# SiLU in an attention block's first linear layer by one tanh and one fused VectorE step

## The chip, the cores and the metric

The kernel runs on one core of a Trainium2 chip. The time is device microseconds (us) of one execution, the median of the runs shown. Engines are named as in the profile: PE (TensorE, with PEld for its weight loads), DVE (VectorE), ACT (ScalarE), POOL (GpSimd), SP (SyncE, which only issues transfers here). They run their own instruction streams and meet at semaphores.

## The reference

A pre-norm transformer block in float32 on 32 sequences of 256 tokens with 128 features: layer norm, a small two-layer network with SiLU between the layers, attention with 16 heads of 64 and a window mask, an output projection with a residual, then a second layer norm and a feed-forward part with exact GELU and a residual.

```python
h = jax.nn.silu(x @ W1.T + b1) @ W2.T + b2
qkv = h @ Wg.T + bg
q, k, v = jnp.split(qkv, 3, axis=-1)
...
dots = jnp.einsum('bhid,bhjd->bhij', q, k) * HEAD_DIM ** (-0.5)
dots = jnp.where(j >= i + WINDOW, -jnp.inf, dots)
out = jnp.einsum('bhij,bhjd->bhid', softmax(dots), v)
```

SiLU is z · sigmoid(z), with z the output of the first linear layer plus its bias. It occurs only there, on 128 features x 8192 tokens. It is needed before q, k and v of a token can be computed.

## The kernel before

Work goes by **groups** of 512 tokens (two sequences): 16 groups, features on the 128 partitions, tokens along the free dimension. Every float32 product is made of three reduced-precision ones (helper `split_product`, L173 to L175): each operand is split into a high part (`_hi`, a rounded copy) and a low part (`_lo`, the difference).

A **prologue** (0 to about 33 us) prepares group 0 alone: layer norm, transposition (`tx`), first linear layer (`m1`), SiLU, second linear layer (`m2`), then the first k, q and v. Meanwhile POOL makes the low parts of the big weights (L349, 2048 and then 1024 columns; L357 and L360 for the late weights). PE runs matmuls that serve only to keep it active (`keep_warm`, L522), six of them between `m1` and `m2`.

Then come the groups, each of 16 **slots**, one per head and sequence (`group`, hand-written order on every engine; groups 1 to 14 are a loop). In a slot PE does the scores (L459), the attention values of three slots ago (L489), one q or k product, the transposes of the probabilities of two slots ago (L471), and by the table `TASK_B` one more task. Among those are the tasks for the next group: `tx` in slot 3, `m1` in slot 4, `m2` in slot 12. DVE does the row maxima (L817), the reciprocals of the row sums (L829), low parts (L788) and a copy of probabilities (L869); ACT the exponentials (L631) and high parts; POOL the softmax normalisation (`normalise`, four instructions at L298) and the parts of the attention output (L309, L312).

SiLU of the next group is laid into those slots. ACT makes e = exp(-z) out of PSUM in slot 4 (L652, tile `e1`). DVE makes z (L852) and 1 + e (L854) in slot 5, and reciprocals of 128 columns each in slots 6, 7 (two) and 8 (L861). POOL multiplies in slot 9 (L317) and makes `s_hi` and `s_lo` in slot 10 (L322, L324). For group 0, in the prologue, DVE does all of it: L852, L854, then for each half of 256 columns a reciprocal (L917) and a product (L919), with `s_hi` of the half by ACT (L705), and at last `s_lo` of both halves (L787). PE's `m2` waits for `s_ready`, which the second of these `s_lo` raises.

The last group makes no SiLU. A feed-forward stage of 16 steps (from about 1172 us on) ends the kernel, without SiLU.

Of the kernel before, what the change touches and what calls it, by code (L numbers as in the profile page):

```python
# [37 lines left out]
P = 128  # L38
# [27 lines left out]
def preln_block(nc, x, w1t, w2t, wgt, wot, fw1, fw2, biases, out):  # L66
    ctx = ExitStack()
    with ctx:
        def sb(name, shape, dt=F32):
            return ctx.enter_context(nc.sbuf_tensor(name, shape, dt))  # L70
# [4 lines left out]

        x_all = sb("x_all", [P, GROUPS * BLOCKS * DIM])
        bias = sb("bias", [P, N_BIAS])
        neg_b1 = sb("neg_b1", [P, 1])
        w_hi = sb("w_hi", [P, N_W], F32R)
        w_lo = sb("w_lo", [P, N_W], F32R)  # L80
        work = sb("work", [P, 12 * 512])
# [61 lines left out]
        tx_done, xnt_hi_ready, xnt_ready = sem("tx_done"), sem("xnt_hi_ready"), sem("xnt_ready")  # L143
        m1_done, e1_ready, z1_ready = sem("m1_done"), sem("e1_ready"), sem("z1_ready")

        silu_step, s_ready = sem("silu_step"), sem("s_ready")
        silu0_step, s0_hi_ready = sem("silu0_step"), sem("s0_hi_ready")
        m2_done, h_hi_ready, h_ready = sem("m2_done"), sem("h_hi_ready"), sem("h_ready")
        q_done, q_hi_ready, q_ready = sem("q_done"), sem("q_hi_ready"), sem("q_ready")
        k_done, k_hi_ready, k_ready = sem("k_done"), sem("k_hi_ready"), sem("k_ready")  # L150
# [63 lines left out]

        MOMENTS_AT, DEVIATIONS_AT, NORMAL_AT = 0, 1, 2
        F_MOMENTS_AT, F_DEVIATIONS_AT, F_NORMAL_AT = 5, 6, 7
        SILU_AT = {6: (0,), 7: (1, 2), 8: (3,)}
        SILU_START, SILU_PRODUCT, SILU_PARTS = 5, 9, 10

        def present(task, first, last):  # L220

# [45 lines left out]
        def _(pool):  # L267
# [44 lines left out]
                pool.tensor_tensor(o_lo[:, p, cols], o_f32[:, s % 2, :], o_hi[:, p, cols].bitcast(F32),  # L312
                                   ALU.subtract).then_inc(o_ready, 1)

            def silu_product(it):
                pool.wait_ge(silu_step, it * 4 - 1)
                pool.tensor_tensor(z1[:, :], z1[:, :], e1[:, :], ALU.mult).then_inc(silu_step, 1)  # L317

            def silu_parts(it):
                pool.wait_ge(silu_step, it * 4)  # L320
                pool.sem_inc(pool_passed, 1)
                pool.tensor_scalar(s_hi[:, :], z1[:, :], 1.0, 1.0, ALU.mult, ALU.mult).then_inc(silu_step, 1)  # L322
                pool.wait_ge(silu_step, it * 4 + 1)
                pool.tensor_tensor(s_lo[:, :], z1[:, :], s_hi[:, :].bitcast(F32),  # L324
                                   ALU.subtract).then_inc(s_ready, 1)

            def group(it, first=False, last=False):
                for s in range(SLOTS):
                    late = s == SILU_PARTS + 1
                    if not late and not (first and s < 4):  # L330
                        values_parts(it * SLOTS + s - 4, (s - 4) % SLOTS, it * PAIRS + s // 2 - 2, first)
                    if not (first and s == 0):
                        normalise(it * SLOTS + s - 1, (s - 1) % SLOTS)
                    if late:
                        values_parts(it * SLOTS + s - 4, (s - 4) % SLOTS, it * PAIRS + s // 2 - 2, first)
                    if s == SILU_PRODUCT and not last:
                        silu_product(it + 1)
                    if s == SILU_PARTS and not last:
                        silu_parts(it + 1)
                    if s == DEVIATIONS_AT:  # L340
                        inverse_deviations(it + 1, mv_ready, rstd_step, rstd_ready)
                    if s == F_DEVIATIONS_AT and last:
                        inverse_deviations(0, f_mv, f_rstd_step, f_rstd)
# [276 lines left out]
        def _(act):  # L620
# [14 lines left out]
            def evacuate(task, ps=None):  # L635
                kind, it, i = task
                ps = (qk_ps if kind in "qk" else misc) if ps is None else ps
                if kind == "q":
                    act.wait_ge(q_done, it * 8 + i + 1)
                    identity(q_hi[:, i % 2, :], ps[:, :], B_QKV + i).then_inc(q_hi_ready, 1)  # L640
                elif kind == "k":
                    act.wait_ge(k_done, it * 8 + i + 1)
                    identity(k_hi[:, i % 2, :], ps[:, :], B_QKV + PAIRS + i).then_inc(k_hi_ready, 1)
                elif kind == "v":
                    act.wait_ge(v_done, it * 8 + i + 1)
                    act.copy(v[:, i % 4, i // 4 * 512:i // 4 * 512 + 512], ps[:, :]).then_inc(v_ready, 1)  # L646
                elif kind == "tx":
                    act.wait_ge(tx_done, it + 1)
                    act.copy(xnt_hi[:, :], ps[:, :]).then_inc(xnt_hi_ready, 1)
                elif kind == "m1":  # L650
                    act.wait_ge(m1_done, it + 1)
                    act.activation(e1[:, :], ps[:, :], ACT.Exp, bias=neg_b1[:, 0:1], scale=-1.0).then_inc(  # L652
                        e1_ready, 1)
                elif kind == "m2":
                    act.wait_ge(m2_done, it + 1)
                    identity(h_hi[:, :], ps[:, :], B_2).then_inc(h_hi_ready, 1)
# [42 lines left out]
            act.wait_ge(w12_ready, 1)  # L699
            evacuate(("m1", 0, 0))  # L700
            act.copy(w_hi[:, W_V:W_O], w_raw[:, W_V:W_O]).then_inc(wg_hi_ready, 1)
            for half in range(2):
                cols = slice(half * SEQ, half * SEQ + SEQ)
                act.wait_ge(silu0_step, 2 * half + 2)
                act.copy(s_hi[:, cols], z1[:, cols]).then_inc(s0_hi_ready, 1)  # L705
            evacuate(("m2", 0, 0))
            evacuate(("k", 0, 0), FIRST_K_PS)
            evacuate(("q", 0, 0))
# [74 lines left out]
        def _(dve):  # L783
# [62 lines left out]
                    dve.wait_ge(ty_done, it + 1)  # L846
                    dve.tensor_tensor(x_group(it), misc[:, :], x_group(it), ALU.add).then_inc(x1_ready, 1)

            def silu_start(it):

                dve.wait_ge(e1_ready, it + 1)
                dve.tensor_scalar(z1[:, :], misc[:, :], bias[:, B_1:B_1 + 1], None,  # L852
                                  ALU.add).then_inc(z1_ready, 1)
                dve.tensor_scalar(e1[:, :], e1[:, :], 1.0, None, ALU.add).then_inc(silu_step, 1)  # L854

            def silu_reciprocal(it, n):

                a = e1[:, n * P:(n + 1) * P]
                if n == 0:
                    dve.wait_ge(silu_step, it * 4 - 2)  # L860
                last = dve.reciprocal(a, a)  # L861
                if n == BLOCKS - 1:
                    last.then_inc(silu_step, 1)

            def probs_t_out(g, s, first):
                dve.wait_ge(t_done, g * 2 + 2)
# [4 lines left out]
            def group(it, first=False, last=False):  # L871
                for s in range(SLOTS):
                    g = it * SLOTS + s
                    row_maxima(g, s, first)
                    if not (first and s == 0):
                        reciprocals(g - 1, (s - 1) % SLOTS)
                    kind, ahead, i = task_a(s)
                    if not (last and ahead):
                        evacuate((kind, it + ahead, i))
                    if not (first and s < 2):  # L880
                        probs_t_out(g - 2, (s - 2) % SLOTS, first)
                    b_task = TASK_B.get(s)
                    if present(b_task, first, last):
                        evacuate((b_task[0], it + b_task[1], b_task[2]))
                    following = 0 if last else it + 1
                    if s == MOMENTS_AT and not first:
                        if last:
                            dve.wait_ge(x1_ready, 2)
                        moments(following, it + 1, stats_done, mv_ready)
                    if s == NORMAL_AT + 1 and first:  # L890
                        dve.wait_ge(x_rest_in, 16)
                    if s == NORMAL_AT:
                        normal_x(following, it + 1, rstd_ready, xn_ready)
                    if s == F_MOMENTS_AT and last:
                        moments(1, 0, f_stats, f_mv)
                    if s == F_NORMAL_AT and last:
                        normal_x(1, 0, f_rstd, f_xn)
                    if s == SILU_START and not last:
                        silu_start(it + 1)
                    for n in SILU_AT.get(s, ()) if not last else ():  # L900
                        silu_reciprocal(it + 1, n)

            dve.wait_ge(x_in, 16)
            moments(0, 0, stats_done, mv_ready)
            normal_x(0, 0, rstd_ready, xn_ready)
            dve.wait_ge(bias_in, 16)
            dve.tensor_scalar(neg_b1[:, :], bias[:, B_1:B_1 + 1], -1.0, None, ALU.mult)
            dve.wait_ge(w12_in, 32)
            dve.tensor_copy(w_hi[:, W_1:W_G], w_raw[:, W_1:W_G]).then_inc(w12_hi_ready, 1)
            dve.wait_ge(w12_hi_ready, 1)  # L910
            low(w_lo[:, W_1:W_G], w_raw[:, W_1:W_G], w_hi[:, W_1:W_G]).then_inc(w12_ready, 1)
            evacuate(("tx", 0, 0))
            silu_start(0)
            dve.wait_ge(silu_step, 1)
            for half in range(2):
                cols = slice(half * SEQ, half * SEQ + SEQ)
                dve.reciprocal(e1[:, cols], e1[:, cols]).then_inc(silu0_step, 1)  # L917
                dve.wait_ge(silu0_step, 2 * half + 1)
                dve.tensor_tensor(z1[:, cols], z1[:, cols], e1[:, cols], ALU.mult).then_inc(silu0_step, 1)  # L919
            for half in range(2):  # L920
                cols = slice(half * SEQ, half * SEQ + SEQ)
                dve.wait_ge(s0_hi_ready, half + 1)
                last = low(s_lo[:, cols], z1[:, cols], s_hi[:, cols])
            last.then_inc(s_ready, 1)
            dve.wait_ge(x_1_in, 16)
            moments(1, 1, stats_done, mv_ready)
            evacuate(("m2", 0, 0))
# [88 lines left out]
```

## Time and profile before

| what | value |
|---|---|
| time, median of 3 runs | 1291.99 us (1291.91 to 1292.42) |
| profiled execution, its own time | 1289.1 us |
| span in that profile (first to last instruction) | 1287.3 us |
| PE busy | 1253.4 us, 97% |
| ACT busy | 1053.8 us, 82% |
| DVE busy | 1007.1 us, 78% |
| POOL busy | 876.7 us, 68% |
| mean granted TensorE clock | 0.995 |

The rows of the profile come from one execution. Its own time is 2.9 us below the median of the other runs; differences worked out within the trace are applied to both. A row of the timeline gives the start, the duration, the engine, the line, the operation, what is written and read, and how many instructions are merged in it; in brackets stands how long the engine was idle before it and what ended that. Instructions of one engine overlap slightly, so that starts differ by less than the durations.

### The profile page before, as it was taken

The page shows a single profiled execution, that of the slowest core. Times are in us where ns is not written, and L with a number is a line of the kernel's source. Part 1 is how long each engine was busy: PE and PEld are TensorE (multiplying, and loading weights), DVE is VectorE, ACT ScalarE, POOL GpSimd, SP SyncE. Part 2 cuts the span into 40 slices and gives each one's busy share as a digit, 9 for nine tenths or more (in the row PEclk, how much of TensorE's full clock was granted, in tenths as well). Part 3 has the DMA queues.
Part 4 walks back from the last instruction along what each step waited for, and adds up shares of the span by engine and source line. Part 5 has one row for each costly group of instructions (what it writes and reads, how often), then busy time and mean ns, then how long its engine had stood idle before and what let it go on. Part 6 is the DMA issues. An engine that isn't in the chain of part 4 may idle for free.

```text
span 1287.3 us, 33461 instructions
## 1 busy us (share of the span) xinstructions
PE 1253.4 (97%) x9460; PEld 922.8 (72%) x9460; DVE 1007.1 (78%) x3685; ACT 1053.8 (82%) x3159; POOL 876.7 (68%) x1692
## 2 busy tenths in 40 slices
PE   5999999999999999999999999999999999998998
PEld 2777777777777777777777777777777777775776
DVE  6877878787878778787878787787878787776996
ACT  2888888888888888888888888888888888886886
POOL 5576767667676767677676767676776767675563
PEclk8999999999999999999999999999999999999999
DMA  7000000000000000000000000000000000000111
GB/s 216 2 2 2 2 1 0 1 0 1 0 1 0 0 1 0 1 0 1 0 1 0 1 1 0 1 0 1 0 1 0 1 1 0 2 2 1 41 41 50
DMA packets 12419, 12.10 MB, mean 9 GB/s; under 512 B 544, under 2 KB 10016, under 8 KB 12192
## 3 DMA queue, kind: packets, MB, share of 16 engines
q1 hardware_dynamic: 12320, 11.16, 2.9%
q14 instruction: 83, 0.68, 0.2%
q8 instruction: 16, 0.26, 0.1%
HBM read 6.96 MB, written 4.19 MB: 9 GB/s over the span
## 4 chain that ended last, share of the span: by engine, by line
PE 89%; DVE 8%; issue 2%; ACT 0%; POOL 0%; DMA 0%; DVEq 0%; POOLq 0%; ACTq 0%
PE bank L489 18%; PE bank L459 18%; PE bank L471 17%; PE bank L173 14%; PE bank L175 10%; PE bank L174 10%; DVE xn L805 2%; DVE o_lo L787 1%; DVE stats L793 1%; DVE x_all L951 1%; PE bank L413 1%; DVE s_lo L787 1%; PE bank L435 1%; DVE xnt_lo L787 0%; DVE work L817 0%
## 5 line engine op out<-in xcount | busy, mean ns | idle before, releaser
L298 POOL TENSOR_SCALAR work<-work,inv_sum 128x192 f32<-128x192 f32 (+1 forms) x1024 | 446.3, 455 | 315.5 <-DVE inv_sum L829 315.4
L631 ACT ACTIVATE work<-work,neg_max 128x192 f32<-128x192 f32 (+1 forms) x1024 | 480.7, 475 | 0.0
L817 DVE CUSTOM_DVE_ANT_0 work<-bank,mask 128x192 f32<-128x192 f32 (+1 forms) x1024 | 335.6, 384 | 94.9 <-PE bank L459 75.4
L471 PE MATMUL bank<-ident,work 128*128 128x128 f32 x2048 | 265.2, 272 | 1.6 <-POOL work L298 1.4
L471 PEld LDWEIGHTS bank<-ident,work 128*128 128x128 f32 x2048 | 238.6, 140 | 37.7 <-POOL work L298 2.8
L489 PE MATMUL bank<-work,v 128*64 128x256 f32 (+1 forms) x2048 | 250.3, 365 | 7.6 <-issue 7.4
L312 POOL TENSOR_TENSOR o_lo<-o_f,o_hi 128x256 fp32r<-128x256 f32 x256 | 189.7, 741 | 21.3
L631 ACT ACTIVATION_READ_ACCUMULATOR work<-work,neg_max 128x1 f32 x1024 | 196.6, 192 | 0.0
L489 PEld LDWEIGHTS bank<-work,v 128*64 128x64 f32 x2048 | 126.2, 136 | 80.1 <-issue 11.9
L459 PE MATMUL bank<-k_hi,q_hi 64*128 64x192 f32 (+1 forms) x1024 | 168.5, 326 | 0.2 <-DVE row_max L817 0.2
L869 DVE COPY work<-bank 128x448 f32<-128x448 f32 x256 | 157.4, 615 | 1.8 <-PE bank L471 1.8
L459 PEld LDWEIGHTS bank<-k_hi,q_hi 64*128 64x128 f32 x1024 | 96.7, 185 | 83.9 <-issue 82.4
L646 ACT COPY v<-bank 128x512 f32<-128x512 f32 x128 | 75.2, 588 | 87.8 <-PE bank L175 87.8
L788 DVE SCALAR_TENSOR_TENSOR q_lo<-bank,bias,q_hi 128x512 fp32r<-128x512 f32 x128 | 95.7, 748 | 65.1 <-ACT q_hi L622 64.9
L622 ACT ACTIVATE o_f<-bank,bias 128x256 f32<-128x256 f32 x256 | 118.3, 462 | 31.3 <-PE bank L489 30.7
L459 PE MATMUL bank<-k_lo,q_hi 64*128 64x192 f32 (+1 forms) x1024 | 142.7, 275 | 0.0
L459 PE MATMUL bank<-k_hi,q_lo 64*128 64x192 f32 (+1 forms) x1024 | 142.7, 274 | 0.0
L788 DVE SCALAR_TENSOR_TENSOR k_lo<-bank,bias,k_hi 128x512 fp32r<-128x512 f32 x128 | 96.0, 750 | 58.6 <-ACT k_hi L622 57.5
L662 ACT COPY work<-bank 128x448 f32<-128x448 f32 x256 | 134.1, 524 | 1.7 <-PE bank L471 1.5
L173 PE MATMUL bank<-h_hi,w_hi 128*128 128x512 f32 x256 | 127.9, 500 | 0.3 <-DVE q_lo L788 0.2
L309 POOL TENSOR_SCALAR o_hi<-o_f 128x256 fp32r<-128x256 f32 x256 | 104.1, 406 | 6.1 <-ACT o_f L622 2.5
L622 ACT ACTIVATE k_hi<-bank,bias 128x512 fp32r<-128x512 f32 x128 | 87.2, 681 | 22.4 <-PE bank L175 22.4
(103 smaller groups left out, 2236.1 us busy)
## 6 DMA issues: line engine op xcount, KB each, us to landing
out<-x_all SPq DMA_DIRECT2D x16, 256.0 KB, 2.3
work<-in_wgt SPq DMA_DIRECT2D x1, 1536.0 KB, 6.6
x_all<-in_x SPq DMA_DIRECT2D x2, 256.0 KB, 4.9
late_raw<-in_wot SPq DMA_DIRECT2D x1, 512.0 KB, 7.7
late_raw<-in_fw SPq DMA_DIRECT2D x2, 256.0 KB, 7.8
work<-in_w1t SPq DMA_DIRECT2D x1, 64.0 KB, 2.5
work<-in_w2t SPq DMA_DIRECT2D x1, 64.0 KB, 2.9
bias<-in_biases SPq DMA_DIRECT2D x1, 16.0 KB, 2.6
```

The lines of the kernel that those rows point to most:

```text
L173: eng.matmul(out_ap, w[0], a[0], start=first, stop=False)
L298: last = pool.tensor_scalar(a, a, inv_sum[:, s % 4, 2 * hd + i:2 * hd + i + 1], 1.0, ALU.mult, ALU.mult)
L312: pool.tensor_tensor(o_lo[:, p, cols], o_f32[:, s % 2, :], o_hi[:, p, cols].bitcast(F32), ALU.subtract).then_inc(o_ready, 1)
L459: last = pe.matmul(s_ps[hd][:, M_OFF[i]:M_OFF[i] + KEYS[i]], q[head, p % 2, queries], k[head, p % 2, keys], start=n == 0, stop=n == 2)
L471: last = pe.transpose(t_ps[hd][:, SEQ * n + P * i:SEQ * n + P * (i + 1)], probs[:, s % 4, hd, SEQ * i + P * j:SEQ * i + P * (j + 1)], iden ...
L489: last = pe.matmul(dst, v[:, 2 * b + j, head:head + HEAD_DIM], src, start=j == 0, stop=j == 1)
L622: return act.activation(dst, src, ACT.Identity, bias=bias[:, col:col + 1])
L631: last = act.activation(a, a, ACT.Exp, bias=neg_max[:, s % 4, n:n + 1], scale=SCALE, accum_out=row_sum[:, s % 4, n:n + 1])
L662: act.copy(probs_t[:, s % 2, 0, PT_FROM:], t_ps[0][:, PT_FROM:]).then_inc(pt_ready[0], 1)
L788: return dve.scalar_tensor_tensor(out=dst, in0=src, scalar=bias[:, col:col + 1], in1=hi.bitcast(F32), op0=ALU.add, op1=ALU.subtract)
L817: last = dve.tensor_tensor_reduce(out=probs[:, s % 4, hd, SEQ * i:SEQ * i + KEYS[i]], in0=s_ps[hd][:, M_OFF[i]:M_OFF[i] + KEYS[i]], in1=ma ...
L869: dve.tensor_copy(probs_t[:, s % 2, 1, PT_FROM:], t_ps[1][:, PT_FROM:]).then_inc(pt_ready[1], 1)
```

## The change

e is replaced by t = tanh(z/2), made by the same ACT instruction with another function, scale and bias (`half_b1`, b1/2, in place of `neg_b1`). DVE makes z/2 in one instruction (`half_z`: add the bias, multiply by 0.5) and then (t + 1) · z/2 in one instruction of two SBUF inputs (`silu`). The addition, the reciprocals and POOL's product are gone. In the groups, `half_z` stands in slot 5 and `silu` in slot 6; POOL's parts stay in slot 10. In the prologue nothing is halved any more: one `silu`, one `s_hi`, one `s_lo` of 512 columns.

```diff
-                    act.activation(e1[:, :], ps[:, :], ACT.Exp, bias=neg_b1[:, 0:1], scale=-1.0).then_inc(
+                    act.activation(e1[:, :], ps[:, :], ACT.Tanh, bias=half_b1[:, 0:1], scale=0.5).then_inc(
                         e1_ready, 1)
...
-            for half in range(2):
-                cols = slice(half * SEQ, half * SEQ + SEQ)
-                act.wait_ge(silu0_step, 2 * half + 2)
-                act.copy(s_hi[:, cols], z1[:, cols]).then_inc(s0_hi_ready, 1)
+            act.wait_ge(silu_ready, 1)
+            act.copy(s_hi[:, :], z1[:, :]).then_inc(s_hi_ready, 1)
...
-            def silu_start(it):
+            def half_z(it):
 
                 dve.wait_ge(e1_ready, it + 1)
-                dve.tensor_scalar(z1[:, :], misc[:, :], bias[:, B_1:B_1 + 1], None,
-                                  ALU.add).then_inc(z1_ready, 1)
-                dve.tensor_scalar(e1[:, :], e1[:, :], 1.0, None, ALU.add).then_inc(silu_step, 1)
-
-            def silu_reciprocal(it, n):
-
-                a = e1[:, n * P:(n + 1) * P]
-                if n == 0:
-                    dve.wait_ge(silu_step, it * 4 - 2)
-                last = dve.reciprocal(a, a)
-                if n == BLOCKS - 1:
-                    last.then_inc(silu_step, 1)
+                dve.tensor_scalar(z1[:, :], misc[:, :], bias[:, B_1:B_1 + 1], 0.5, ALU.add,
+                                  ALU.mult).then_inc(z1_ready, 1)
+
+            def silu(it):
+
+                dve.wait_ge(z1_ready, it + 1)
+                dve.scalar_tensor_tensor(out=z1[:, :], in0=e1[:, :], scalar=1.0, in1=z1[:, :], op0=ALU.add,
+                                         op1=ALU.mult).then_inc(silu_ready, 1)
...
-            silu_start(0)
-            dve.wait_ge(silu_step, 1)
-            for half in range(2):
-                cols = slice(half * SEQ, half * SEQ + SEQ)
-                dve.reciprocal(e1[:, cols], e1[:, cols]).then_inc(silu0_step, 1)
-                dve.wait_ge(silu0_step, 2 * half + 1)
-                dve.tensor_tensor(z1[:, cols], z1[:, cols], e1[:, cols], ALU.mult).then_inc(silu0_step, 1)
-            for half in range(2):
-                cols = slice(half * SEQ, half * SEQ + SEQ)
-                dve.wait_ge(s0_hi_ready, half + 1)
-                last = low(s_lo[:, cols], z1[:, cols], s_hi[:, cols])
-            last.then_inc(s_ready, 1)
+            half_z(0)
+            silu(0)
+            dve.wait_ge(s_hi_ready, 1)
+            low(s_lo[:, :], z1[:, :], s_hi[:, :]).then_inc(s_ready, 1)
```

On DVE, in the prologue between the transposed input's low part and the statistics of group 1's input, this stands before (line, operation, out<-in, size, and the semaphores waited for; `z` and `e` are the tiles z1 and e1):

```order
L787 TENSOR_TENSOR xnt_lo<-bank,xnt_hi 128x512 [waits xnt_hi_ready]
L852 TENSOR_SCALAR z<-bank,bias 128x512 [waits e1_ready]
L854 TENSOR_SCALAR e<-e 128x512
L917 RECIPROCAL e<-e 128x256 [waits silu_step]
L919 TENSOR_TENSOR z<-z,e 128x256 [waits silu0_step]
L917 RECIPROCAL e<-e 128x256
L919 TENSOR_TENSOR z<-z,e 128x256 [waits silu0_step]
L787 TENSOR_TENSOR s_lo<-z,s_hi 128x256 [waits s0_hi_ready] x2
L793 BN_STATS stats<-x_all 128x6 [waits x_1_in]
```

And this in the changed kernel:

```order
L777 TENSOR_TENSOR xnt_lo<-bank,xnt_hi 128x512 [waits xnt_hi_ready]
L842 TENSOR_SCALAR z<-bank,bias 128x512 [waits e1_ready]
L848 SCALAR_TENSOR_TENSOR z<-e,z 128x512 [waits z1_ready]
L777 TENSOR_TENSOR s_lo<-z,s_hi 128x512 [waits s_hi_ready]
L783 BN_STATS stats<-x_all 128x6 [waits x_1_in]
```

Eight instructions have become three; each of the two new ones waits for the one before it.

On ACT, the changed kernel's stream from its start to `h_hi` reads as follows; it has one more table load further on, ahead of the first GELU, and no other, as the kernel before:

```order
L686 ACT_TABLE_LOAD
L686 ACTIVATE table_probe<-minus_half 128x4 [waits consts_ready]
L641 CAST xnt_hi<-bank 128x512 [waits tx_done,bias_in]
L690 CAST w_hi<-work 128x2048 [waits wg_in]
L644 ACTIVATE e<-bank,half_b 128x512 [waits m1_done,w12_ready]
L693 CAST w_hi<-work 128x1024
L695 CAST s_hi<-z 128x512 [waits silu_ready]
L614 ACTIVATE h_hi<-bank,bias 128x512 [waits m2_done]
```

The tanh (L644) stands where the exponential stood, with no table load around it.

## Rows read from the trace of the kernel before

**Rows 1.** Busy time by stretch: A:B length, engine busy (instructions), granted clock, DMA.
```profile
0.00:33.30 33.30, 18.62 (x45) 9.30 (x45) 21.06 (x35) 9.52 (x13) 16.98 (x17) 0.85 0.68 209
...
574.87:645.88 71.01, 70.63 (x560) 52.14 (x560) 55.84 (x214) 59.80 (x189) 50.13 (x102) 1.00 0.00 1
```

**Rows 2.** Waits between 103 and 1160 us: total, times, longest.
```profile
PEld bank L459 <- DVE q_lo L788: 0.7, 2, 0.4
```

**Rows 3.** Timeline of the prologue, PE and ACT.
```profile
0.74 1.28 ACT L694 ACT_TABLE_LOAD   x1 [0.74 <-PEq L1009]
...
10.47 0.47 PE L173 MATMUL bank<-xnt_hi,w_hi 128*128 128x512 f32 x1 [0.69 <-DVE xnt_lo L787]
...
11.25 5.31 PE L522 MATMUL bank<-x_all,ident 128*128 128x512 f32 x12
...
11.51 0.69 ACT L652 ACTIVATE e<-bank,neg_b 128x512 f32<-128x512 f32 x1
...
26.35 0.80 PE L173 MATMUL bank<-s_hi,w_hi 128*128 128x512 f32 x1 [9.79 <-DVE s_lo L787]
...
28.04 0.69 ACT L622 ACTIVATE h_hi<-bank,bias 128x512 fp32r<-128x512 f32 x1 [6.28 <-PE bank L175]
...
29.66 0.47 PE L173 MATMUL bank<-h_hi,w_hi 128*128 128x512 f32 x1
```

**Rows 4.** Timeline of the prologue, DVE alone.
```profile
12.23 0.75 DVE L852 TENSOR_SCALAR z<-bank,bias 128x512 f32<-128x512 f32 x1 [1.90 <-ACT e L652]
12.90 3.39 DVE L854 TENSOR_SCALAR e<-e 128x512 f32<-128x512 f32 x1
16.32 1.75 DVE L917 RECIPROCAL e<-e 128x256 f32<-128x256 f32 x1
18.11 0.66 DVE L919 TENSOR_TENSOR z<-z,e 128x256 f32<-128x256 f32 x1
...
20.46 0.87 DVE L919 TENSOR_TENSOR z<-z,e 128x256 f32<-128x256 f32 x1
21.25 4.71 DVE L787 TENSOR_TENSOR s_lo<-z,s_hi 128x256 fp32r<-128x256 f32 x1
```

**Rows 5.** POOL: L349's two instructions (min/median/max ns), timeline, and the chain's first normalisation.
```profile
L349 POOL TENSOR_TENSOR w_lo<-work,w_hi x2: 2532/3526/4519, 11.5 to 16.0; 128x2048 fp32r<-128x2048 f32 x1, 128x1024 fp32r<-128x1024 f32 x1
...
19.16 1.90 POOL L357 TENSOR_SCALAR w_hi<-late_raw 128x2048 fp32r<-128x2048 f32 x1
21.14 4.54 POOL L360 TENSOR_TENSOR w_lo<-late_raw,w_hi 128x2048 fp32r<-128x2048 f32 x1
...
39.47 1.35 POOL work L298 x3
```

**Rows 6.** One tile's or line's instructions over the whole run: shortest/median/longest ns.
```profile
L733 ACT CAST o_hi<-z x16: 609/620/622, 1174.4 to 1274.4; 128x512 fp32r<-128x512 f32 x16
...
L788 DVE SCALAR_TENSOR_TENSOR q_lo<-bank,bias,q_hi x128: 719/751/756, 32.0 to 1145.5; 128x512 fp32r<-128x512 f32 x128
```

**Rows 7.** Granted clock (after the busy times), by stretch, around the prologue's idle PE.
```profile
19.00:19.10 0.10, 0.00 (x0) 0.53 0.89 246
...
29.20:29.30 0.10, 0.10 (x1) 0.78 0.00 0
```

**Rows 8.** Groups of instructions by shape, 33 to 1160 us: busy us, mean ns.
```profile
L861 DVE RECIPROCAL e<-e 128x128 f32<-128x128 f32 x60 | 54.6, 931 | 0.0
...
L317 POOL TENSOR_TENSOR z<-z,e 128x512 f32<-128x512 f32 x15 | 19.3, 1287 | 0.0
```

**Rows 9.** Timeline of one loop group, slots 5 to 7, DVE, POOL and PE.
```profile
623.98 0.80 DVE L854 TENSOR_SCALAR e<-e 128x512 f32<-128x512 f32 x1
...
623.76 0.73 POOL L312 TENSOR_TENSOR o_lo<-o_f,o_hi 128x256 fp32r<-128x256 f32 x1
626.51 1.74 POOL L298 TENSOR_SCALAR work<-work,inv_sum 128x192 f32<-128x192 f32 x4 [2.02 <-DVE inv_sum L829]
...
629.62 1.03 PE L471 MATMUL bank<-ident,work 128*128 128x128 f32 x8
```

More of the change, by code:

```diff
@@ L77, in preln_block @@
         bias = sb("bias", [P, N_BIAS])
-        neg_b1 = sb("neg_b1", [P, 1])
+        half_b1 = sb("half_b1", [P, 1])
         w_hi = sb("w_hi", [P, N_W], F32R)
@@ L144, in preln_block @@
         m1_done, e1_ready, z1_ready = sem("m1_done"), sem("e1_ready"), sem("z1_ready")
-        silu_step, s_ready = sem("silu_step"), sem("s_ready")
-        silu0_step, s0_hi_ready = sem("silu0_step"), sem("s0_hi_ready")
+        silu_ready, s_hi_ready, s_ready = sem("silu_ready"), sem("s_hi_ready"), sem("s_ready")
         m2_done, h_hi_ready, h_ready = sem("m2_done"), sem("h_hi_ready"), sem("h_ready")
@@ L216, in preln_block @@
         F_MOMENTS_AT, F_DEVIATIONS_AT, F_NORMAL_AT = 5, 6, 7
-        SILU_AT = {6: (0,), 7: (1, 2), 8: (3,)}
-        SILU_START, SILU_PRODUCT, SILU_PARTS = 5, 9, 10
+        SILU_START, SILU_AT, SILU_PARTS = 5, 6, 10
         def present(task, first, last):
@@ L313, in values_parts @@
                                    ALU.subtract).then_inc(o_ready, 1)
-            def silu_product(it):
-                pool.wait_ge(silu_step, it * 4 - 1)
-                pool.tensor_tensor(z1[:, :], z1[:, :], e1[:, :], ALU.mult).then_inc(silu_step, 1)
             def silu_parts(it):
-                pool.wait_ge(silu_step, it * 4)
+                pool.wait_ge(silu_ready, it + 1)
                 pool.sem_inc(pool_passed, 1)
-                pool.tensor_scalar(s_hi[:, :], z1[:, :], 1.0, 1.0, ALU.mult, ALU.mult).then_inc(silu_step, 1)
-                pool.wait_ge(silu_step, it * 4 + 1)
+                pool.tensor_scalar(s_hi[:, :], z1[:, :], 1.0, 1.0, ALU.mult, ALU.mult).then_inc(s_hi_ready, 1)
+                pool.wait_ge(s_hi_ready, it + 1)
                 pool.tensor_tensor(s_lo[:, :], z1[:, :], s_hi[:, :].bitcast(F32),
@@ L335, in group @@
                         values_parts(it * SLOTS + s - 4, (s - 4) % SLOTS, it * PAIRS + s // 2 - 2, first)
-                    if s == SILU_PRODUCT and not last:
-                        silu_product(it + 1)
                     if s == SILU_PARTS and not last:
@@ L898, in group @@
                     if s == SILU_START and not last:
-                        silu_start(it + 1)
-                    for n in SILU_AT.get(s, ()) if not last else ():
-                        silu_reciprocal(it + 1, n)
+                        half_z(it + 1)
+                    if s == SILU_AT and not last:
+                        silu(it + 1)
             dve.wait_ge(x_in, 16)
@@ L906, in _ @@
             dve.wait_ge(bias_in, 16)
-            dve.tensor_scalar(neg_b1[:, :], bias[:, B_1:B_1 + 1], -1.0, None, ALU.mult)
+            dve.tensor_scalar(half_b1[:, :], bias[:, B_1:B_1 + 1], 0.5, None, ALU.mult)
             dve.wait_ge(w12_in, 32)
```

## The prediction

> **What bounds the kernel now.** I read the busy time by stretch first. It splits the kernel into two regimes [rows 1]. A group in the loop takes 71.01 us and PE is busy for 70.63 of them, at the full granted clock; DVE has 15 us free, ACT 11, POOL 21. The remaining 0.38 us lie at the loop's end. The list of waits confirms it: in 1057 us of groups, the most that PE's side waited for DVE is 0.7 us in 4 waits, and no wait of PE for POOL or ACT is listed beside it [rows 2]. So the groups are bound by PE, and SiLU's work there is laid beside it. The other regime is the prologue: of 33.3 us PE is busy 18.6, much of it with matmuls that only keep it active, and the mean clock is 0.85 [rows 1].
>
> The timeline of the prologue then shows what it waits for. PE ends its last keep-warm matmul at 16.56 us (11.25 + 5.31) and starts `m2` at 26.35, 9.79 us idle, released by DVE's `s_lo` [rows 3]. The exponential starts at 11.51. From there to 26.35 the chain is SiLU and nothing else: 14.84 us.
>
> **What the prologue's chain consists of.** The DVE rows are not what the operations cost. L854 takes 3.39 us, and the first `s_lo` of 256 columns 4.71 us, while an L919 of the same size takes 0.66 and 0.87 [rows 4]. POOL's rows explain all four: its first L349 runs from 11.48 to 16.00, and L854 ends at 16.29; its second ends at 18.48 and the first L919 at 18.77; L357 ends at 21.06 and the second L919 at 21.33; L360 ends at 25.68 and the first `s_lo` at 25.96 [rows 4, 5]. Each of these DVE instructions ends 0.27 to 0.29 us behind the end of the POOL instruction that ran when it was issued. I read this as: such a DVE instruction is held until POOL's current instruction ends, and then gets its turn before POOL's next. The second half shows too: POOL's second L349 needs 2.53 us for 1024 columns where 2048 took 4.52 [rows 5], so half of 4.52 plus about the 0.29 us of L854.
>
> **The new chain, step by step.** (1) tanh in place of exp, same size, same operands: 0.69 us [rows 3]; `half_z` reads PSUM as L852 does, 12.23 to 12.98 [rows 4]. Nothing changes up to 12.98. (2) `silu` waits for `half_z` and is issued at about 13.03, in the middle of POOL's first L349. No row shows an operation of this kind with both inputs in SBUF. Its bounds: not held, it ends at 13.03 + 0.75 = 13.78, the 0.75 of L788, the same operation with one input in PSUM [rows 6]; held, it gets its turn at 16.00 and needs twice the 0.27 to 0.29 us of a 256-column L919 behind the release, so it ends at 16.55. I take the held end, since it has two SBUF inputs as L919 and `s_lo` do, and every one of these that met POOL was held. (3) `s_hi` on ACT, 512 columns: 0.62 us [rows 6], from 16.58 to 17.20. ACT has nothing else queued there. (4) `s_lo` is issued at about 17.23. POOL's second L349 now starts behind `silu` at 16.55 and needs 2.53 − 0.29 = 2.24, to 18.79. `s_lo` is held to there and ends at 18.79 + 0.55 = 19.34. (5) `m2` starts 0.05 later, at 19.39.
>
> The sum: 26.35 − 19.39 = **7.0 us** off the chain. Seen by parts: two reciprocals of 1.74 us [rows 4], the 4.71 us behind L360 in which PE waited for a half `s_lo`, the second half and the products go; what comes is a wait of 3.0 us and one of 1.6 us behind POOL.
>
> Behind `m2`, the distance to the first k product was 29.66 − 26.35 = 3.31 us, through `h_hi` and `h_lo` [rows 3]. Its `h_lo` now runs beside L357 or L360. That costs nothing: L788 has one input in PSUM, and its 128 q instructions all lie between 719 and 756 ns in a run in which POOL is busy two thirds of the time [rows 6]. Then **TensorE's clock**. It fell to half 2.5 us after PE went idle, at about 19.0 us, and rose at about 29.2, some 2.9 us after `m2` started [rows 7]. PE does the same things up to 16.56 in the new kernel, so the clock falls at 19.0 too, just ahead of `m2` at 19.39, and `m2` still runs slowly. I assume the same 2.9 us to the rise, hence the same 3.31 us. If the clock stayed up, `m2` would take 1.04 us to ACT's start as `m1` did, instead of 1.69 [rows 3]: 0.65 us more gain. If it rose later, matmuls of 0.40 to 0.63 us each would stretch; 15 of them (five products) at 0.2 us more make 3 us less gain at worst.
>
> What is late next: POOL's late weights. L357 and L360 are not ahead of anything in the new chain; they end at about 26.0 (25.68 plus 0.3), while the first softmax normalisation, at 39.47 before [rows 5], would be due near 32. The prologue's gain is not caught there.
>
> **The groups.** Per group, DVE loses L854 (0.80), four reciprocals (3.72) and gains one `silu` of 0.55 to 1.0; POOL loses a product of 1.29 us [rows 8]. On the path: nothing, PE is the cover, 70.63 of 71.01 us. The risk is in slot 6, where `silu` replaces a reciprocal of 0.93 us and can be held behind POOL's normalisation, and POOL behind it. In the loop L854 was held too, by the POOL instruction that began at 623.76 and ended at 624.49, and ended at 624.78; it lost half a microsecond, no more [rows 9]. PE transposes at 629.62 what POOL finished normalising at 628.25, a slack of 1.37 us [rows 9], against 0.55 us by which `silu` can push one POOL instruction. Nothing of it reaches PE. Fifteen groups times zero. This is why 5 us less DVE and POOL work per group (75 us in all) buys no time.
>
> The Trainium skill has a rule on this very point (SBUF — State Buffer, Who interferes with whom): a VectorE instruction with two SBUF inputs contends with a GpSimd instruction that reads SBUF, and whichever is second is blocked for the whole of the other. By that rule step 2 is held and the sum is 7.0 us; without it, 10.4 us (below). The trace agrees for L919 and `s_lo`, and shows nothing on the fused form.
>
> **Rivals.**
> A. *Both holds, as above*: profiled execution 1289.1 − 7.0 = 1282.1, median 1292.0 − 7.0 = **1285.0 us**. With the clock kept up, 1284.3. 67%.
> B. *The fused step is not held.* For it: L788, the same operation, never was. It ends at 13.78, `s_hi` at 14.43, `s_lo` is held to 16.00 and ends at 16.55, just as PE's keep-warm ends at 16.56. PE does not go idle, the clock stays up: 9.75 + 0.65 = 10.4 us, 1281.6. 14%.
> C. *The gain is cut.* Either `s_lo` misses its turn at 18.79 and waits out L357 too (about 1.9 us more: 1286.9), or the clock rises late (up to 3 us: 1288.0). Four of four held instructions got the next turn, which speaks against the first. 10%.
> D. *No gain.* Something behind `m2` that isn't SiLU sets the start of group 0, POOL's weights or the last input transfer, or 7 us come back elsewhere; 1290 to 1294. The margin of 6 us on POOL speaks against it. 5%.
> E. *Slower: the tanh forces table switches.* The load at the kernel's start took 1.28 us [rows 3]. If tanh and exp did not live in one table, each of 15 groups would load twice, 2.56 us on ACT ahead of the softmax exponentials; beyond the 1.37 us of slack [rows 9] PE would wait 1.19 us a group. The prologue's 7.0 us are eaten from 0.47 us a group on; at 1.19 the time is 1285.0 + 17.9 = 1302.9. Against it: the changed program has the same two loads as before, none around the tanh. 4% for this or any other loss in the loop.
>
> **Numbers.** Predicted 1285.0. A (67%) covers 1284.2 to 1285.8, since the turns on DVE and POOL are known to 0.1 us each and the clock to 0.7; B adds 14% down to 1281.3; up to 1286.6 lie A's tail and part of C. So 1281.3 to 1286.6 holds 8 in 10. What can be told from no change is about 0.2%, 2.6 us: faster is below 1289.4, which A, B and C give, 0.91; same 0.05; slower 0.04.
>
> **What would show each step.** In the new trace: `silu` in the prologue about 3.5 us long and ending near 16.55 (B: 0.75 us); `s_lo` near 2.1 us long, ending near 19.35; POOL's second L349 still near 2.5 to 2.8 us; `m2` at 19.4, PE idle for 2.8 us ahead of it; the clock down at 19.0 and up near 22.3; the loop group at 71.0 us with PE busy for 70.6, DVE lower by about 4 us and POOL by 1.3. I am wrong if the loop group's length changes at all, which would mean that PE's busy time was partly a hidden wait, or if `silu` ends at another POOL boundary.

## The result, and the profile after

| what | before | changed |
|---|---|---|
| median of the runs | 1291.95 us (1291.12 to 1292.42, 4 runs) | 1283.64 us (1283.07 to 1284.57, 4 runs) |
| ratio to before | | 0.9937, 95% interval 0.992 to 0.9954 |
| profiled execution, its own time | 1289.1 us | 1284.57 us |
| span in that profile | 1287.3 us | 1282.8 us |

The medians differ by 8.3 us (by the interval, 5.9 to 10.3), against a forecast of 7.0; the two profiled executions by only 4.5. So both the place and the size have to be looked at. The timeline of the changed kernel's prologue, DVE alone, answers to [rows 4]:

```profile
12.24 0.75 DVE L842 TENSOR_SCALAR z<-bank,bias 128x512 f32<-128x512 f32 x1 [2.07 <-ACT e L644]
13.03 3.74 DVE L848 SCALAR_TENSOR_TENSOR z<-e,z 128x512 f32<-128x512 f32 x1
17.45 2.07 DVE L777 TENSOR_TENSOR s_lo<-z,s_hi 128x512 fp32r<-128x512 f32 x1 [0.68 <-ACT s_hi L695]
```

The timeline of all engines shows the others' part, and answers to [rows 3] and [rows 5]; POOL's row merges two instructions:

```profile
11.52 0.68 ACT L644 ACTIVATE e<-bank,half_b 128x512 f32<-128x512 f32 x1
11.70 7.28 POOL L341 TENSOR_TENSOR w_lo<-work,w_hi 128x2048 fp32r<-128x2048 f32 x2 [5.17 <-ACT w_hi L690]
...
16.80 0.62 ACT L695 CAST s_hi<-z 128x512 fp32r<-128x512 f32 x1 [3.66 <-DVE z L848]
...
19.57 0.80 PE L172 MATMUL bank<-s_hi,w_hi 128*128 128x512 f32 x1 [3.17 <-DVE s_lo L777]
...
22.88 0.77 PE L172 MATMUL bank<-h_hi,w_hi 128*128 128x512 f32 x1
23.44 0.63 PE L173 MATMUL bank<-h_lo,w_hi 128*128 128x512 f32 x1
...
27.79 0.36 PE L451 MATMUL bank<-k_hi,q_hi 64*128 64x192 f32 x2
```

The tanh takes what the exponential took. The fused step is issued at 13.03 and needs 3.74 us, where the same operation with one input in PSUM needed 0.75 [rows 6]; it ends at 16.77. `s_lo`, issued at 17.45, needs 2.07 and ends at 19.52, and `m2` starts at 19.57 instead of 26.35: 6.78 us earlier. POOL's pair runs from 11.70 to 18.98, 7.28 us where it was 7.00: its second instruction, of 1024 columns, takes 2.80 us instead of 2.53, since it in turn waited for DVE.

But not all of the 6.78 us arrive. Between `m2` and the first scores lie 27.79 − 19.57 = 8.22 us, where the kernel before needed 33.33 − 26.35 = 6.98. The k product's matmuls still take 0.63 to 0.77 us. The granted clock of PE (the column behind the busy times) tells why:

```profile
25.40:25.50 0.10, 0.10 (x1) 0.50 0.00 0
...
25.60:25.70 0.10, 0.10 (x2) 0.92 0.00 0
```

The clock came back at 25.6 us, 6.0 us behind the start of `m2`, not 2.9 as in the kernel before [rows 7]. From there I follow one landmark through both kernels in the chain of work: eight matmuls of the attention values in group 0, the same in the last group, and the end. Before:

```profile
55.89 0.98 PE bank L489 x8
...
1151.18 0.98 PE bank L489 x8
```

and after:

```profile
50.32 0.98 PE bank L481 x8
...
1145.24 0.98 PE bank L481 x8
```

The first landmark is 5.57 us earlier, the last 5.94, the end only 4.5. The groups thus give 0.37 us together. The stretches show a group as it was, with less work beside PE, to be compared with [rows 1] (a loop group), and the first steps of the feed-forward stage:

```profile
569.18:640.18 71.00, 70.62 (x559) 52.13 (x559) 52.97 (x210) 59.78 (x189) 49.09 (x101) 1.00 0.00 0
...
1172.00:1174.00 2.00, 1.82 (x6) 0.62 0.00 0
1174.00:1176.00 2.00, 2.00 (x6) 0.52 0.03 8
```

DVE is busy 2.9 us less in this stretch, POOL 1.0 us, and the group takes 71.00 instead of 71.01 us. At 1172 to 1176 the changed kernel's clock is at half, behind about 4 us in which PE had little to do; in the first trace of before it stayed up there. From the last landmark to the end the changed kernel needs 1.4 us more. The dip is the difference that the clock shows there, and it belongs to no edit, as the third trace of the kernel before (below) has one too; but that trace is only 0.7 us longer in this part, so the dip need not explain all of the 1.4 us.

### The profile page after: what moved, and what is told of

It is laid out like the page before. It is cut to its first block, busy times and chain, and to the rows that moved or that the text cites. A ratio compares the mean times of both kernels' runs of the same rounds, so it can differ in the third digit from the quotient of the medians.

```text
span 1282.8 us, 33338 instructions
## 1 busy us (share of the span) xinstructions
PE 1256.0 (98%) x9460; PEld 924.7 (72%) x9460; DVE 955.4 (74%) x3620; ACT 1053.4 (82%) x3158; POOL 861.0 (67%) x1677
## 3 DMA queue, kind: packets, MB, share of 16 engines
HBM read 6.96 MB, written 4.19 MB: 9 GB/s over the span
## 4 chain that ended last, share of the span: by engine, by line
PE 90%; DVE 6%; issue 2%; ACT 1%; DMA 1%; POOL 0%; DVEq 0%; SPq 0%; POOLq 0%; ACTq 0%
PE bank L481 18%; PE bank L451 18%; PE bank L463 17%; PE bank L172 14%; PE bank L174 10%; PE bank L173 10%; DVE xn L795 2%; DVE o_lo L777 1%; DVE x_all L929 1%; DVE stats L783 1%; PE bank L405 1%; DMA work<-in_wgt 1%; PE bank L427 1%; DVE s_lo L777 0%; DVE work L807 0%
## 5 line engine op out<-in xcount | busy, mean ns | idle before, releaser
L310 POOL TENSOR_TENSOR o_lo<-o_f,o_hi 128x256 fp32r<-128x256 f32 x256 | 193.8, 757 | 21.3
```

## The experiments

**The two halves of the change apart.** First the new prologue with the old groups:

```diff
+                    act.activation(e1[:, :], ps[:, :], ACT.Tanh if first_m1 else ACT.Exp,
+                                   bias=(half_b1 if first_m1 else neg_b1)[:, 0:1],
+                                   scale=0.5 if first_m1 else -1.0).then_inc(e1_ready, 1)
...
-            silu_start(0)
...
+            dve.scalar_tensor_tensor(out=z1[:, :], in0=e1[:, :], scalar=1.0, in1=z1[:, :], op0=ALU.add,
+                                     op1=ALU.mult).then_inc(silu_step, 1)
```

> The new SiLU in the prologue, the old one (exponential, addition, reciprocals, product) in the 15 groups. Theory: all of the gain lies in the prologue, so this kernel takes as long as the changed one, about 1283.6 us, 8 us below before, within 0.7 us; the loop group stays at 71.0 us. Rival: part of the gain comes from the groups, where DVE and POOL do less; then it loses 2 us or more of it.

Measured: 1284.31 us, ratio 0.994 (0.9926 to 0.9954), beside 0.9937 for the whole change. The gain is in the prologue. The first scores of this kernel, and the matmul of `m2` ahead of them:

```profile
19.33 0.79 PE L174 MATMUL bank<-s_hi,w_hi 128*128 128x512 f32 x1 [2.98 <-DVE s_lo L788]
...
26.29 0.36 PE L460 MATMUL bank<-k_hi,q_hi 64*128 64x192 f32 x2
```

Here 6.96 us lie between the two, as in the kernel before (6.98), and the clock is back at 22.4 us, 3.0 us behind the start of `m2`. The 8.22 us of the changed kernel's trace are thus not a property of the new prologue.

Then the old prologue with the new groups; its diff is the same split the other way round:

> The old prologue, the new SiLU in the 15 groups. Theory: PE is the bound of the groups, so this takes as long as before, 1292.0 us, within 0.7 us, though DVE has about 50 us less work. Rival: the groups bring 0.1 to 0.2 us each, 1289 to 1290.5.

Measured: 1302.28 us, ratio **1.0078** (1.0063 to 1.0092): 10 us slower than before. Neither theory had that. The waits of this kernel between 103 and 1160 us have a line that stands out:

```profile
DVE work L813 <- issue: 44.6, 18, 3.3
```

DVE stands idle, up to 3.3 us at a time, and nothing that the profile shows released it. It does so at the point where its loop jumps back: 3.07 us ahead of the row at 173.25 us, for one. The page of the profile lists 83 packets of the instruction queue for this kernel. So it does for the kernel before and for the new prologue with the old groups, while the changed one has 18:

```profile
q14 instruction: 83, 0.68, 0.2%
```

```profile
q14 instruction: 18, 0.15, 0.0%
```

(before, then changed.) The kernel before has the gap as well, at the end of each group on DVE, 2.16 us long:

```profile
598.02 0.36 DVE L817 CUSTOM_DVE_ANT_0 work<-bank,mask 128x192 f32<-128x192 f32 x1 [2.16 <-issue]
```

So a second theory: DVE's instructions are fetched anew when the loop jumps back, depending on where the loop body lies in its stream. The Trainium skill has the mechanism (Runtime: NRT & Kernel Launch, Instruction fetch mechanics): an engine's instruction memory is filled in blocks of 256 instructions and holds two of them for engines other than PE; a taken branch to a target outside of these waits for a DMA. DVE's loop body has 314 instructions before and 309 after (counted in the programs), more than one block and fewer than two, so that by this rule it fits or doesn't, depending on its start. The three kernels start it at 274, 265 and, in the one with the old prologue and new groups, 271. That the start decides is tested next. Which instruction a block begins with is shown by no run: if blocks of 256 were counted from the program's first instruction, all three bodies would lie in the second and third block and fit, so the count must begin elsewhere or the rule works otherwise here.

**The place of the loop alone.** The changed kernel, with nothing but this at the start of DVE's stream, where DVE has nothing to do until 3.6 us:

```diff
+            for _ in range(6):
+                dve.sem_inc(dve_passed, 1)
             dve.wait_ge(x_in, 16)
```

> The changed kernel with six semaphore increments added at the very start of DVE's stream, where DVE waits for the first input anyway; DVE's loop then starts at the same place of its instruction stream as in the kernel with the old prologue and the new groups. Theory, from that run, in which DVE stood idle for 3.1 us at the loop's start and a group took 71.9 us: the position of DVE's loop body in the stream decides whether its instructions are fetched anew in every iteration. Then this kernel shows 83 instruction packets instead of 18, groups of 71.9 us, and 1283.6 + 14 x 0.9 = about 1295 to 1296 us, slower than the kernel before, though six idle-time instructions are all that was added. Rival: the old prologue itself did it; then 1283.6 us, unchanged.

Measured: 1295.24 us, ratio to before 1.0027 (1.0016 to 1.0038), with 83 packets on the instruction queue. Six increments cost the changed kernel 11.6 us and turn it into one that is slower than before. A group of it, and DVE at the loop's jump:

```profile
572.95:644.78 71.83, 70.68 (x558) 52.20 (x559) 52.39 (x210) 59.98 (x189) 49.02 (x101) 1.00 0.00 1
...
596.97 0.36 DVE L807 CUSTOM_DVE_ANT_0 work<-bank,mask 128x192 f32<-128x192 f32 x1 [3.03 <-issue]
```

71.83 us for the work that took 71.00; 3.03 us of idle DVE where 2.16 had been hidden. Around this jump, from 592 to 598 us, the instruction queue moves three packets; around the jump of the kernel before, from 594 to 600, two; in the changed kernel, from 585 to 597, none. DVE has some slack toward PE, and the longer gap breaks it. Why the gap is 3.03 us here and 2.16 in the kernel before was not tested.

The reverse, 54 increments with the old prologue and the new groups, and the same 54 with the kernel before:

> The old prologue, the new SiLU in the groups, and 54 semaphore increments at the start of DVE's stream. Theory: they move DVE's loop body away from the place where it is fetched anew; the 10 us that the old prologue with the new groups was slower go, and the time is that of before, 1292.0 us within 1, with 18 instruction packets and groups of 71.0 us. This is then the fair test of the groups' share: none. Rival: groups stay at 71.9 us, 1302 us.

> The kernel before with the same 54 increments. Theory: its DVE loop was fetched anew in each iteration too (83 instruction packets, DVE idle up to 2.4 us at the loop's start), hidden by DVE's slack of the old groups: now 18 packets, groups still 71.0 us, and the time is unchanged, 1291 to 1292.5. Rival: the refetch cost something in before; then the time falls by 1 us or more.

Measured: 1292.68 us (ratio 1.001, 1.0001 to 1.0019) and 1293.93 us (1.0018, 1.0009 to 1.0027), both with 18 packets. The first has lost the 10 us. The second is 2 us slower than expected, since 54 increments aren't free: DVE's first row starts at 5.78 instead of 3.71 us. Both bear that alike, so they can be compared with each other by their landmarks. Old prologue, new groups:

```profile
79.63 0.98 PE bank L483 x8
...
1152.71 0.98 PE bank L483 x8
```

and the kernel before, both with 54 increments:

```profile
79.67 0.98 PE bank L489 x8
...
1152.75 0.98 PE bank L489 x8
```

1073.08 us in both. With the fetch out of the way, the new SiLU in the groups is worth nothing. The three traces of the kernel before without increments need 1073.51 (77.67 to 1151.18), 1073.85 and 1074.01 us, 0.4 to 0.9 us more. The hidden refetches are the likely cause, though not a shown one: among the kernels with 18 packets one trace, that with nine keep-warm matmuls (below), needs 1073.51 us too.

**The hold behind POOL.** Here the prologue keeps z/2 and the SiLU in PSUM, so that each DVE instruction has one SBUF input, and four keep-warm matmuls stand where six did:

```diff
-            half_z(0)
-            silu(0)
+            dve.tensor_scalar(misc[:, :], misc[:, :], bias[:, B_1:B_1 + 1], 0.5, ALU.add,
+                              ALU.mult).then_inc(z1_ready, 1)
+            dve.wait_ge(z1_ready, 1)
+            dve.scalar_tensor_tensor(out=misc[:, :], in0=e1[:, :], scalar=1.0, in1=misc[:, :], op0=ALU.add,
+                                     op1=ALU.mult).then_inc(silu_ready, 1)
...
-            low(s_lo[:, :], z1[:, :], s_hi[:, :]).then_inc(s_ready, 1)
+            low(s_lo[:, :], misc[:, :], s_hi[:, :]).then_inc(s_ready, 1)
```

> The changed kernel whose prologue keeps z/2 and the SiLU in PSUM (each DVE instruction then has one SBUF input), and with four keep-warm matmuls, ending near 14.7 us. Theory of the hold by two SBUF inputs: the fused step takes 0.75 us and ends near 13.8, s_hi near 14.4, s_lo 0.7 us and ends near 15.15, m2 starts near 15.2 instead of 19.57, and the clock stays up: 4.4 + 2 = 6.4 us less than the changed kernel, about 1277. Rival: the fused step was slow for another reason (its form, the busy POOL as such); then it still ends at POOL's boundary near 16.5 and the gain is under 1 us.

Measured: 1280.81 us, ratio 0.9911 (0.9897 to 0.9925). The timeline of this kernel:

```profile
11.55 6.87 POOL L341 TENSOR_TENSOR w_lo<-work,w_hi 128x2048 fp32r<-128x2048 f32 x2 [5.07 <-ACT w_hi L690]
...
12.91 0.69 DVE L903 SCALAR_TENSOR_TENSOR bank<-e,bank 128x512 f32<-128x512 f32 x1
...
14.26 0.69 DVE L777 TENSOR_TENSOR s_lo<-bank,s_hi 128x512 fp32r<-128x512 f32 x1 [0.65 <-ACT s_hi L695]
...
15.00 0.50 PE L172 MATMUL bank<-s_hi,w_hi 128*128 128x512 f32 x1 [0.27 <-DVE s_lo L777]
```

The same two operations, beside the same POOL instructions, take 0.69 us each instead of 3.74 and 2.07. `m2` starts at 15.00, and POOL's pair is down to 6.87 us. The hold is due to the second SBUF input and not to the form of the instruction. The fused step writes to PSUM here as well, but `s_lo` still writes to SBUF and is free too, so it is the input that counts. Some instructions with a single input in SBUF are held as well: L854 was one [rows 4], and here is another, on DVE in group 0 of this kernel:

```profile
23.92 1.78 DVE L814 TENSOR_SCALAR neg_max<-row_max 128x4 f32<-128x4 f32 x1
```

Four columns, 1.78 us, where the same line needs 0.17 us at 27.63 and later. It ends at 25.70, when POOL's late low weights (21.09 + 4.58) had just ended. The prologue had become short enough to meet them. That is part of the 3.8 us missing to the expected 1277: the first scores start at 21.29 us, 6.5 us ahead of the changed kernel's, but the landmark in group 0 at 45.01, only 5.3 us ahead. Another part is in the expectation, whose 2 us for the clock were taken from the changed kernel's trace with its late return. The rest is not traced.

The same hold from POOL's side: the changed kernel with POOL's first 2048 columns in two instructions of 1024.

> The changed kernel, with POOL's first low part of the big weights (2048 columns, 4.5 us) made in two instructions of 1024 columns. Theory: a DVE instruction with two SBUF inputs is held to the end of POOL's current instruction and then gets its turn. POOL's first piece ends near 14.0, so the fused step ends near 14.5 instead of 16.77; s_hi near 15.2; s_lo is issued in the second piece (14.5 to 16.8) and ends near 17.3; m2 starts near 17.4 instead of 19.57, and PE is idle for 1 us instead of 3.2, so the clock stays up: 2.2 + 2 = about 4 us less, 1279.5. Rival: the hold lasts for all that POOL has queued, or has nothing to do with its instructions' lengths; then the fused step still ends near 16.8.

Measured: 1280.56 us, ratio 0.9917 (0.9901 to 0.9934). DVE's timeline:

```profile
12.89 1.59 DVE L848 SCALAR_TENSOR_TENSOR z<-e,z 128x512 f32<-128x512 f32 x1
15.16 2.07 DVE L777 TENSOR_TENSOR s_lo<-z,s_hi 128x512 fp32r<-128x512 f32 x1 [0.69 <-ACT s_hi L695]
```

The fused step ends at 14.48 (expected 14.5) and `s_lo` at 17.23 (17.3). A held instruction waits for POOL's current instruction, not for its queue. The time is 1.1 us above the expected 1279.5; that was not traced.

**The clock in the prologue.** Nine keep-warm matmuls instead of six (`WARM = (2, 1, 9, 1)`):

> The changed kernel with nine instead of six keep-warm matmuls between m1 and m2: they end near 19.0 us instead of 16.4, ahead of m2 at 19.57. Theory: with no idle PE the clock stays at full speed in the prologue; m2 takes 1.04 instead of 1.69 us to ACT's start, and the k product's matmuls 0.40 instead of 0.63 us: 1.9 to 2.3 us less than the changed kernel, about 1281.6. Rival: the clock is not the reason for the slow matmuls, and the time is unchanged, or worse if the warm matmuls reach past 19.57.

Measured: 1283.04 us, ratio 0.9932 (0.9918 to 0.9946), beside 0.9937 of the change: 0.6 us, inside the uncertainty, and less than was expected. In its trace the clock stays at full speed from 16 to 34 us, the k product's matmuls take 0.40 us, and the first landmark comes at 48.56, against 50.32 in the changed kernel's trace. But two other traces with the changed prologue have it at 48.84 and 48.92 without any more warm matmuls. That PE without an idle stretch keeps its clock here is shown; its worth is 0.3 to 1.8 us, as the moment of the clock's return falls.

**The kernel before, again.** Two more looks at the kernel before:

> The kernel before, unchanged, for a second trace. The trace that the prediction used has a time of 1289.1 us, 2.9 below the median of the other runs; its feed-forward stage had no dip of TensorE's clock at its start, those of five other kernels had one. Expected if the clock is what differs: a time of 1290.5 to 1292.5, the same prologue to 0.3 us, and the difference in stretches in which the granted clock is at half. Rival: another stage is longer at full clock.

> The kernel before, unchanged, for a third trace, with the same expectations as for the second: 1290.5 to 1292.5 us, and the difference to the first trace in half-clock stretches of the prologue and of the feed-forward stage's start.

Measured: 1289.43 and 1291.03 us. The second trace is like the first, which the prediction used. The third has the landmark in group 0 0.69 us later than the first (56.58) and the dip in the feed-forward stage; its clock in 12 us there, and that of the first trace in the same stretch:

```profile
1172.00:1184.00 12.00, 9.05 (x36) 0.86 0.00 1
```

```profile
1172.00:1184.00 12.00, 8.49 (x37) 1.00 0.00 1
```

The second trace, at 1289.43, misses its expectation of 1290.5 to 1292.5 us; the third, at 1291.03, meets it. Between the first and the third lie 1.9 us: 0.7 in the prologue and 0.7 behind the last landmark, where the clock moved at other times, and 0.5 in the groups, where the clock stayed up in both and the cause is open. The moment of the clock's return behind `m2` is 2.9, 3.2 and 4.9 us in the three traces of the kernel before.

**A version that beats both.** PSUM in the prologue, four warm matmuls, and POOL's late low weights in eight instructions of 256 columns:

```diff
-            pool.tensor_tensor(w_lo[:, W_O:N_W], late_raw[:, :], w_hi[:, W_O:N_W].bitcast(F32),
-                               ALU.subtract).then_inc(wof_ready, 1)
+            for n in range(8):
+                a, b = W_O + n * 256, W_O + n * 256 + 256
+                last = pool.tensor_tensor(w_lo[:, a:b], late_raw[:, a - W_O:b - W_O], w_hi[:, a:b].bitcast(F32),
+                                          ALU.subtract)
+            last.then_inc(wof_ready, 1)
```

> The kernel with the prologue's SiLU in PSUM and four keep-warm matmuls, and POOL's late low weights in eight pieces of 256 columns. In the run with one piece DVE's instruction on the row maxima's 4 columns took 1.78 us, ending as POOL's piece ended. Theory: held by POOL to the end of its current instruction; with pieces of about 0.6 us the hold is at most that, the first groups gain 1.0 to 1.3 us, 1279.6. Rival: it is not POOL's instruction that holds it; unchanged at 1280.8.

Measured: **1278.23 us**, ratio 0.9898 (0.9883 to 0.9914), 5.4 us below the changed kernel. The small DVE instruction has shrunk from 1.78 us, so it was POOL's instruction that held it:

```profile
23.87 0.73 DVE L817 TENSOR_SCALAR neg_max<-row_max 128x4 f32<-128x4 f32 x1
```

The landmark in group 0 is at 43.91, 1.1 us ahead of the kernel with POOL's late low weights in one piece, as expected (1.0 to 1.3). The medians differ by 2.6 us; the other 1.5 us are not traced.

## Why the prediction was right, and where it wasn't

*What bounds the kernel.* Right, though one row was misread: the wait of PE's side for DVE in [rows 2] is 0.7 us in two waits, not four. The groups are bound by PE, and their share of the gain is nil: 1073.08 us against 1073.08 us in the padded pair. All of the gain lies in the prologue (0.994 against 0.9937).

*The hold, steps 2 and 4.* Right, and the case that decided between 1285.0 and 1281.6. The fused step ended at 16.77 (forecast 16.55), `s_lo` at 19.52 (19.34), `m2` started at 19.57 (19.39). The 0.2 us are POOL's later start, 11.70 instead of 11.48; the transfer of the big weights took 7.0 us from issue to landing instead of 6.6. In the kernel with the new prologue and old groups POOL started at 11.46 and `m2` at 19.33. The ground that the prediction gave was not enough by its rows: it took the held end because of the two SBUF inputs, while L854, held for 3.39 us, has one. Only the run with PSUM showed that the second input is what holds the fused step. The rule of the Trainium skill (SBUF — State Buffer, Who interferes with whom) holds for the fused form too: 3.74 us with two SBUF inputs, 0.69 us with one.

*The clock.* The step "I assume the same 2.9 us to the rise" failed in the profiled execution. The clock came back after 6.0 us and took 1.24 us of the gain. In two other traces with the new prologue it came back after 3.0 and 3.9 us, and `m2` was 6.96 and 7.01 us ahead of the first scores, which is what the step assumed. The case of a late clock was named with rival C, with 3 us as its worst. What was missed is that the moment is not a property of the kernel: three traces of the kernel before have the first landmark at 55.84, 55.89 and 56.58, three with the new prologue at 48.84, 48.92 and 50.32. The means are 56.10 and 49.36, a difference of 6.7 us; with the 0.4 us of the groups in the profiled pair, 7.1 us. That this comes so close to the forecast's 7.0 is in part luck, as the groups' 0.4 us were in none of its terms and the mean of three traces moves with the clock.

*The size.* 8.3 us by the medians, within the range, though below the 1284.2 to 1285.8 that case A was given. The mechanism is A's, not B's: the held step stands in the trace. Of the 1.2 us beyond 7.1 no trace shows a cause; the interval of 5.9 to 10.3 us covers them. The clock fits them, without being shown: of 23 further executions of the kernel before, the fifteen with a mean granted clock of 0.993 took 1291.1 to 1292.7 us, the six with 0.994 took 1290.2 to 1291.3, and the single ones with 0.992 and 0.995 took 1292.2 and 1290.1. The traces of the kernel before have 0.995, 0.995 and 0.994, so they are among its quick executions, and its median has lost more to the clock than they show.

*The groups' working.* "DVE lower by about 4 us" was 2.9 in the stretch shown. By the lines themselves it is 3.5 a group: L854's 12.0 and the reciprocals' 54.6 us against 13.4 us of `silu`, over fifteen groups; the two stretches cut DVE's stream at different instructions. POOL's 1.3 was 1.0. `silu` takes 0.73 us in group 0 and 0.90 in the loop, within the 0.55 to 1.0 given. No wait of PE came of it.

*The rivals.* E, the table switches, did not occur; all sixteen tanh instructions take 0.68 to 0.69 us. The way in which this change could really have ended slower than before was on no list: DVE's loop could have come to lie where it is fetched anew with a gap of 3.0 us, at 1295.24. It lies six instructions from there. The trace of before showed the signs, a 2.16 us idle of DVE with no releaser once per group and 83 packets of the instruction queue, and I took neither into account, since they cost next to nothing in that kernel. The 0.04 for slower was given for a reason that did not apply.

## What to carry to other kernels

Where PE is busy 99% of a loop, take work off the other engines for what it does to the prologue, and look there for holds: a DVE instruction that takes several times its usual length and ends with a POOL instruction is paid in POOL's instruction length, so put an input into PSUM or cut POOL's instruction. In a kernel with long hand-written loops, compare the packets of the instruction queue and the idle time "from issue" at a loop's jump before and after any edit, even one in the prologue; when half of a change tried alone comes out far from both theories, look at these first. And before explaining a microsecond, take a second trace of the same kernel.

## What was not expected of the hardware

- Six extra instructions in an idle stretch of DVE cost 11.6 us, 0.83 us in each group, by moving a loop body of 309 instructions; 54 extra ones with another prologue took about 10 us away.
- A gap of 2.16 us at DVE's jump was hidden up to 0.4 to 0.9 us in all; one of 3.03 us cost 0.83 us per group.
- A DVE instruction on four columns took 1.78 us behind a POOL instruction, and 0.73 with POOL's instruction cut into eighths.
- The half clock after PE's idle in the prologue lasted from 18.8 to 25.6 us in one execution, with `m2` from 19.57 on; in three traces of the kernel before it ended 2.9, 3.2 and 4.9 us behind the start of `m2`.
